# Two-layer graph attention on one core: which engine asks for the odd half tiles of the adjacency

## The chip, the cores and the metric

One core of a Trainium2 chip runs the kernel. The metric is device time in microseconds (us), the median of several executions. One more execution was profiled; its rows are quoted below, and times in them count from its own start.

## The reference, cut to what matters

`x` is 8192 x 128 float32. `adj` is 8192 x 8192 int32, zeros and ones, with about four ones in a row; it is 256 MB and is read once.

```
h = relu(layernorm(x))
# layer 0
hw = h @ W;  e = leaky_relu(hw @ a[:D] + (hw @ a[D:]).T)
x = x + elu(softmax(where(adj > 0, e, -1e12)) @ hw)
h = relu(layernorm(x))
# layer 1
Qn = cos_normalize(h @ Wq.T);  Kn = cos_normalize(h @ Wk.T)
p = softmax(where(adj > 0, Kn @ Qn.T, -9e15)) @ h      # h itself for rows without an edge
x = x + 0.5 * p + 0.5 * h
```

## The kernel before

The 8192 nodes are 64 tiles of 128 rows. The kernel finds the edges of each tile (at most 16 a row, 640 a tile), gathers the neighbours' rows by indirect DMA, and works on edges instead of on the dense matrix. There are three parts.

*The front* (to about 95 us) runs over 16 groups of four tiles: layernorm, projection by `W`, and a store of the projected rows to `rows0` in HBM. Beside its second half the first four half tiles of the adjacency are worked on.

*The stream* (about 110 to 820 us) is a pipeline over steps `s`; stage `n` of it handles tile `s - n`. The adjacency row block of a tile, 128 x 8192 int32, comes as two halves of 128 x 4096 (2 MB each), number `i = 2t + h`, into a ring of three buffers (`wide`, `RING = 3`). A half has two readers, which don't wait for each other:

- TensorE, `spread_bits` (L1050 to L1060): eight matmuls of 512 columns on the low bytes, which pack 16 adjacency columns into a word. They add one to `bits_ready` for each half.
- ScalarE, `add_half` (L935 to L941): one pass over all 4096 columns with a running sum, the number of entries. It adds one to `halves_added`. Two instructions appear in the trace, the ACTIVATE and the read of the accumulator.

VectorE then searches the words for the set bits (stages 1 and 2), turns them into a list of edges (stage 3), GpSimd gathers the rows `G` of the neighbours (stage 4, L819), VectorE computes `z` (L1302) and the logits, ScalarE their exp (`weight`, L972), VectorE the selection matrices `collect` (L1274), TensorE the aggregation (L1112; stage 5). Stages 6 to 8 finish layer 0 (`rd` L1311, `hp` L966, exp of `hmin` L987, the sum into `X` L1290), do the second layernorm and the product with `wqk` (the qkv product, L1104), and store the row block to `rows1` (L740). The norms are squared on ScalarE (L980) and inverted on GpSimd (L860).

No planner sets the order; each engine runs its instructions in the order of its `step` function. ScalarE's order in a step (L950 to L991) is: `row_out`, `hp`, the sum of the even half, `weight`, the distances `away` (`measure`, L921), the norms, the sum of the odd half, the exp of `hmin`, `H`. TensorE's (L1090 to L1122) is: a transpose (L1096), the prefix count (L1100, waits for VectorE's `count` L1356), the qkv product, the matmuls of the even half, the aggregation, the matmuls of the odd half, the edge products (L1120).

SyncE asks for all the halves (L715 to L722): load `i` goes into the buffer of half `i - 3` and so waits until `bits_ready` and `halves_added` both reach `i - 2`. In a step SyncE issues an odd load `2s + 3` (after the even half `2s`), an even load `2s + 4` (after the odd half `2s + 1`), and the store of a row block.

```
715         def load_half(i):
717             if i < 2 * T:
719                 after(sp, bits_ready, i - RING + 1)
720                 after(sp, halves_added, i - RING + 1)
721                 sp.dma_start(wide[:, i % RING], adjv[t][:, h * HALF:(h + 1) * HALF])
```

*Layer 1's attention* (820 us to the end) runs over the edge lists already found; it reads no adjacency.

Of the kernel before, what the change touches and what calls it, by code (L numbers as in the profile page):

```python
# [10 lines left out]
T = N // P  # L11
# [10 lines left out]
HALF = N // 2  # L22
RING = 3
# [78 lines left out]
def build(nc, x, adj, w0, a0, wq, wk, out):  # L102
    ctx = ExitStack()
    with ctx:
# [3 lines left out]
        def sem(name):  # L108
            return ctx.enter_context(nc.semaphore(name))
# [17 lines left out]
        wide = room[:, EARLY * LEFT * ROW:].bitcast(I32).rearrange("p (a n) -> p a n", a=RING)  # L127
# [149 lines left out]
        adj_loaded = [sem(f"adj_loaded{b}") for b in range(RING)]  # L277
        planes_ready = sem("planes_ready")
        halves_added = sem("halves_added")
        bits_ready = sem("bits_ready")  # L280
# [85 lines left out]
        adjv = adj.rearrange("(t p) n -> t p n", p=P)  # L366
# [270 lines left out]
        def after(eng, semaphore, value):  # L637


            if isinstance(value, int):  # L640
                if value > 0:
                    eng.wait_ge(semaphore, value)
            else:
                eng.wait_ge(semaphore, value)
                eng.nop(nofuse=True)

        def steps(eng, lags, step, unroll=2, chain=None, marks=0):


            first = lags + unroll  # L650
            for s in range(first):
                step(s, s % unroll)
            turns = (T - first) // unroll
            if chain:
                start = chain.count
            with eng.Fori(0, turns, 1) as i:
                if chain:
                    chain.repeated(i, start, unroll * marks)
                for n in range(unroll):
                    step(i * unroll + (first + n), n)  # L660
            if chain:
                assert chain.links == unroll * marks, chain.links
                chain.count = start + turns * unroll * marks
            for s in range(T, T + lags):
                step(s, s % unroll)

        def due(s, lag):

            return not isinstance(s, int) or 0 <= s - lag < T
# [34 lines left out]
        @block.sync  # L704
        def _(sp):
            for tile, source in ((w0x[:, 0:D], w0), (wq_sb[:], wq), (wk_sb[:], wk)):
                sp.dma_start(tile, source).then_inc(w_loaded, 16)
            for c in range(2):

                sp.dma_start(a_sb[:, 1 - c:2 - c], a0[c * D:(c + 1) * D, :]).then_inc(w_loaded, 16)  # L710
            for c in range(XLOADS):
                sp.dma_start(X[:, c * CHUNK:(c + 1) * CHUNK, :],
                             xv[:, c * CHUNK:(c + 1) * CHUNK, :]).then_inc(x_loaded[c], 16)

            def load_half(i):  # L715

                if i < 2 * T:
                    t, h = i // 2, i % 2
                    after(sp, bits_ready, i - RING + 1)
                    after(sp, halves_added, i - RING + 1)  # L720
                    sp.dma_start(wide[:, i % RING], adjv[t][:, h * HALF:(h + 1) * HALF]) \
                        .then_inc(adj_loaded[i % RING], 16)  # L722

            def store_h(g, par):
                after(sp, h_staged, g + 1)
                sp.dma_start(table0v[:, bass.ds(g * GROUP, GROUP), :], stage[:, par]) \
                    .then_inc(stored0[par], 16)

            for g in range(GROUPS):
                store_h(g, g % 2)  # L730
                if g % 2 and g // 2 < RING + 4:
                    load_half(g // 2)

            def step(s, par):
                if s > 1:
                    load_half(2 * s + RING)
                    load_half(2 * s + RING + 1)
                if due(s, 8):
                    after(sp, row_staged, s - 8 + 1)
                    sp.dma_start(table1t[s - 8], row_out[:, s % ROWS]).then_inc(stored1[s % ROWS], 16)  # L740
            step(0, 0)
            sp.wait_ge(spare_ready, 2)
            sp.dma_start(rows0[0:1, :], spare0[:]).then_inc(spare_stored, 16)
            sp.dma_start(rows1[0:1, :], spare1[:]).then_inc(spare_stored, 16)
            for s in range(1, T + LAGS):
                step(s, s % 2)
            for r in range(ROWS):
                sp.wait_ge(stored1[r], 16 * T // ROWS)
            sp.wait_ge(flag_ready, 1)
            with sp.If(sp.value_load(flag[0:1, 0:1]) != 0):  # L750
                sp.wait_ge(u_ready, T)
                general_sync(sp)
            with sp.Else():
                def step_b(s, ph):
                    if due(s, 4):
                        after(sp, b_out, s - 4 + 1)
                        sp.dma_start(outv[s - 4], hp[:, ph % 2]).then_inc(b_stored[ph % 2], 16)
                steps(sp, LAGS_B, step_b, DEEP)
                for par in range(2):
                    sp.wait_ge(b_stored[par], 16 * T // 2)  # L760
# [136 lines left out]
        def _(act):  # L897
# [37 lines left out]
            def add_half(t, par, h):  # L935

                i = 2 * t + h
                after(act, adj_loaded[i % RING], i // RING * 16 + 16)
                after(act, halves_added, i)
                nc.scalar.activation(summed_half[:], wide[:, i % RING], ACT.Copy,  # L940
                                     accum_out=entries[:, t, h:h + 1]).then_inc(halves_added, 1)  # L941

            for g in range(FREE, GROUPS):
                both(g, g % 2)
                if g % 2:
                    add_half(g // 4 - FREE // 4, g // 4 % 2, g // 2 % 2)
# [3 lines left out]
            def step(s, par):  # L950
# [17 lines left out]
                if new:  # L968
                    add_half(s, par, 0)
# [13 lines left out]
                if new:  # L983
                    add_half(s, par, 1)
# [563 lines left out]
```

## Time and profile before

| | |
|---|---|
| median of 3 executions | 1169.79 us (1169.4 to 1181.62) |
| the profiled execution | 1172.53 us |
| its span, first to last instruction | 1170.8 us |
| TensorE's granted clock over the span | 0.814 of full speed |
| adjacency loads | 128 of 2 MB, 268 MB of the 325.8 MB moved |

Engines are named PE (TensorE matmuls), PEld (its weight loads), DVE (VectorE), ACT (ScalarE), POOL (GpSimd) and SP (SyncE); a `q` behind the name marks an instruction of its sequencer, as a DMA issue is. `room<-in_adj` is an adjacency load: the ring lies in the tensor `room`. A float32 matmul shows as two instructions. In square brackets stands the idle time of the engine ahead of a row, and what ended it.

### The profile page before, as it was taken

What the parts mean: (1) busy time and instruction counts of PE and PEld (TensorE: products, weight loads), DVE (VectorE), ACT (ScalarE), POOL (GpSimd) and SP (SyncE); (2) the same over time, 40 slices, a digit from 0 to 9 for tenths busy, and PEclk for the clock granted to TensorE, in tenths of its full rate; (3) what the DMA queues carried; (4) which work ended last, traced back from release to release, by engine and by line L of the source; (5) the groups of instructions that cost most, each with busy time, mean ns of one, the idle gap of its engine ahead of it and who ended that gap; (6) DMA issues with size and microseconds to landing.
All of it is one profiled execution on the core that took longest, in us unless ns stands there. A gap on an engine that the chain in (4) does not pass through costs nothing.

```text
span 1170.8 us, 19613 instructions
## 1 busy us (share of the span) xinstructions
PE 837.1 (71%) x4120; PEld 559.1 (48%) x4120; DVE 835.0 (71%) x5643; ACT 855.9 (73%) x1569; POOL 773.5 (66%) x821
## 2 busy tenths in 40 slices
PE   4655777887777877777777867877653667777766
PEld 3442444444444544444444434444523656666665
DVE  6847587777877787877767767687743468787786
ACT  3677788888888888888878878888322457766665
POOL 4542355555555556787777777887777777777774
PEclk9887688878787878888777787878555689999998
DMA  7886999999999999999999999998122233333232
GB/s 219 266 273 273 417 401 413 394 407 389 398 386 401 386 385 380 391 404 400 389 369 384 396 385 383 377 392 328 42 44 57 62 68 74 69 69 70 66 72 53
DMA packets 68722, 325.82 MB, mean 278 GB/s; under 512 B 15760, under 2 KB 40770, under 8 KB 52245
## 3 DMA queue, kind: packets, MB, share of 16 engines
q1 hardware_dynamic: 48148, 285.69, 62.1%
q0 software_dynamic: 20480, 39.16, 13.2%
q8 instruction: 25, 0.41, 0.1%
q14 instruction: 69, 0.56, 0.1%
HBM read 316.08 MB, written 12.85 MB: 281 GB/s over the span
## 4 chain that ended last, share of the span: by engine, by line
POOL 30%; DMA 27%; issue 18%; PE 13%; DVE 8%; ACT 3%; POOLq 0%; SPq 0%; DVEq 0%; ACTq 0%
POOL room L813 18%; DMA room<-in_adj 14%; POOL G L819 9%; DMA G<-rows,gather_at 9%; PE bank L1057 5%; DMA rows<-room 2%; ACT summed_half L940 2%; PE bank L1104 2%; DMA room<-rows,edge_node 2%; POOL rs L848 1%; POOL invs L860 1%; PE bank L1112 1%; PE bank L1149 1%; PE bank L1100 1%; DVE top L1222 1%
## 5 line engine op out<-in xcount | busy, mean ns | idle before, releaser
L940 ACT ACTIVATE summed_half<-room 128x4096 uint8<-128x4096 int32 x128 | 462.5, 3613 | 56.2 <-DMA room<-in_adj 51.2
L819 POOL DMA_INDIRECT G<-rows,gather_at x320 | 329.9, 1031 | 160.1 <-issue 120.1
L813 POOL DMA_INDIRECT room<-rows,edge_node x320 | 314.6, 983 | 97.2 <-issue 90.4
L1057 PE MATMUL bank<-room,planes 128*128 128x512 fp8e5 x1024 | 330.3, 477 | 6.8 <-DMA room<-in_adj 6.7
L1057 PEld LDWEIGHTS bank<-room,planes 128*128 128x128 fp8e5 x1024 | 117.6, 116 | 193.2 <-issue 121.8
L1141 PE MATMUL bank<-H,away 128*128 (+1 forms) x640 | 99.1, 309 | 82.8 <-DVE away L1267 82.8
L921 ACT ACTIVATE away<-edge_mid,neg_mid 128x256 f32<-128x256 f32 (+1 forms) x256 | 127.9, 547 | 16.2 <-DVE neg_mid L1382 8.3
L1141 PEld LDWEIGHTS bank<-H,away 128*128 128x128 f32 x640 | 86.6, 213 | 94.5 <-issue 73.1
L1112 PEld LDWEIGHTS bank<-G,collect 128*128 128x128 f32 x640 | 99.3, 232 | 62.8 <-DVE collect L1274 55.4
L1511 DVE CUSTOM_DVE_ANT_0 room<-bank,room 128x128 f32<-128x128 f32 x320 | 72.8, 287 | 77.0 <-DMA room<-rows,edge_node 68.2
L1112 PE MATMUL bank<-G,collect 128*128 128x130 f32 x640 | 103.6, 319 | 30.0 <-DVE collect L1274 29.8
L1100 PE MATMUL bank<-count,tri 128*128 128x2 f32 x128 | 31.4, 315 | 120.2 <-DVE count L1356 120.2
L1274 DVE TENSOR_SCALAR collect<-lane,edge_row,weight 128x128 f32<-128x128 f32 x320 | 95.2, 358 | 27.0 <-ACT weight L972 26.8
L1009 ACT ACTIVATE room<-room,weight 128x130 f32<-128x130 f32 (+1 forms) x320 | 101.1, 391 | 14.1 <-ACT weight L1005 13.4
L1149 PE MATMUL bank<-room,collect 128*128 128x130 f32 x640 | 97.0, 305 | 7.6 <-issue 2.8
L1149 PEld LDWEIGHTS bank<-room,collect 128*128 128x128 f32 x640 | 87.3, 214 | 15.5 <-issue 13.2
L1267 DVE TENSOR_SCALAR away<-away,reach 128x256 f32<-128x256 f32 (+1 forms) x256 | 89.7, 391 | 6.3 <-issue 3.9
L1104 PE MATMUL bank<-wqk,h2T 128*128 128x384 f32 x128 | 89.0, 791 | 2.8 <-DVE h2T L1339 2.8
L1100 PEld LDWEIGHTS bank<-count,tri 128*128 128x128 f32 x128 | 25.9, 253 | 132.0 <-DVE count L1356 125.5
L1120 PEld LDWEIGHTS bank<-row_info,away 128*128 128x128 f32 x640 | 83.5, 196 | 10.7 <-issue 0.6
L860 POOL TENSOR_TENSOR invs<-n2s,minus_half 128x2 f32<-128x2 f32 x64 | 51.0, 797 | 43.8 <-DVE n2s L1431 43.0
L1120 PE MATMUL bank<-row_info,away 128*128 128x21 f32 x640 | 77.9, 262 | 0.0
(156 smaller groups left out, 1381.3 us busy)
## 6 DMA issues: line engine op xcount, KB each, us to landing
room<-in_adj SPq DMA_DIRECT2D x128, 2048.0 KB, 12.5
G<-rows,gather_at POOLq DMA_INDIRECT x320
room<-rows,edge_node POOLq DMA_INDIRECT x320, 6.5
rows<-room SPq DMA_DIRECT2D x16, 264.0 KB, 6.9
rows<-row_out SPq DMA_DIRECT2D x64, 66.0 KB, 13.2
out_rows<-hp SPq DMA_DIRECT2D x64, 64.0 KB
w0x<-in_w SPq DMA_DIRECT2D x1, 64.0 KB, 1.9
room<-in_wq SPq DMA_DIRECT2D x1, 64.0 KB, 2.1
```

Of the source, the lines that this page charges most:

```text
L813: nc.gpsimd.indirect_dma_start(out=rows, out_offset=None, in_=table, in_offset=bass.IndirectOffsetOnAxis(ap=nodes, axis=0)).then_inc(lande ...
L819: nc.gpsimd.indirect_dma_start(out=G[:, par, c], out_offset=None, in_=rows0, in_offset=bass.IndirectOffsetOnAxis(ap=gather_at[:, par, c:c ...
L921: last = nc.scalar.activation(away[:, par, STARTS[h]:STARTS[h] + WIDTH[h]], edge_mid[:, 0:WIDTH[h]], ACT.Abs, bias=neg_mid[:, t, h:h + 1])
L940: nc.scalar.activation(summed_half[:], wide[:, i % RING], ACT.Copy, accum_out=entries[:, t, h:h + 1]).then_inc(halves_added, 1)
L1009: last = nc.scalar.activation(GW[:, par, c, 0:D + 2], edges_of(s - 2, (ph - 2) % DEEP, c)[:, 0:D + 2], ACT.Copy, scale=weight[:, par, c:c ...
L1057: last = nc.tensor.matmul(words[par], planes[:, h * BITS // 2 + k], low_byte[:, i % RING, k * WORDS:(k + 1) * WORDS], start=(h == 0 and k ...
L1104: nc.tensor.matmul(qku[par], h2T[:], wqk[:].rearrange("p a d -> p (a d)"), start=True, stop=True).then_inc(q_ready, 1)
L1112: last = nc.tensor.matmul(agg[odd], collect[:, odd, c], G[:, odd, c, 0:D + 2], start=(c == 0), stop=(c == CHUNKS - 1))
L1120: last = nc.tensor.matmul(by_edge[par][:, c], spread[:, par, c * P:(c + 1) * P], row_info[:, par], start=True, stop=True)
L1141: last = nc.tensor.matmul(u_edge[odd][c], spread[:, odd, c * P:(c + 1) * P], H[:, s - 1, :], start=True, stop=True)
L1149: last = nc.tensor.matmul(agg[odd], collect[:, odd, c], GW[:, odd, c, 0:D + 2], start=(c == 0), stop=(c == CHUNKS - 1))
L1274: last = nc.vector.tensor_scalar(collect[:, par, c], lane[:], edge_row[:, t, c:c + 1], weight[:, par, c:c + 1], ALU.is_equal, ALU.mult)
```

## The change

The loads with an odd number are no longer issued by SyncE. ScalarE issues load `n = i + 3` on its own DMA queue, right behind its sum of half `i`, for even `i`. It first waits until TensorE too has done with half `i` (`bits_ready`) and until its own sum is written (`halves_added`). The even loads stay with SyncE, as do the waits that guard them. Buffers, sizes and the order of all other instructions are the same. In the front, SyncE keeps loads 0, 1, 2, 4 and 6, and ScalarE takes 3 and 5.

```diff
             for g in range(GROUPS):
                 store_h(g, g % 2)
-                if g % 2 and g // 2 < RING + 4:
+                if g % 2 and g // 2 < RING + 4 and (g // 2 < RING or g // 2 % 2 == 0):
                     load_half(g // 2)
 
             def step(s, par):
                 if s > 1:
-                    load_half(2 * s + RING)
                     load_half(2 * s + RING + 1)
...
                 nc.scalar.activation(summed_half[:], wide[:, i % RING], ACT.Copy,
                                      accum_out=entries[:, t, h:h + 1]).then_inc(halves_added, 1)
+                n = i + RING
+                if n % 2 and n < 2 * T:
+                    act.wait_ge(bits_ready, i + 1)
+                    act.wait_ge(halves_added, i + 1)
+                    act.dma_start(wide[:, n % RING], adjv[n // 2][:, n % 2 * HALF:(n % 2 + 1) * HALF]) \
+                        .then_inc(adj_loaded[n % RING], 16)
```

## Rows read from the trace of the kernel before

**Rows 1.** The page's parts 1 and 2: busy time; GB/s in 40 slices.

```profile
PE 837.1 (71%) x4120; PEld 559.1 (48%) x4120; DVE 835.0 (71%) x5643; ACT 855.9 (73%) x1569; POOL 773.5 (66%) x821
...
GB/s 219 266 273 273 417 401 413 394 407 389 398 386 401 386 385 380 391 404 400 389 369 384 396 385 383 377 392 328 42 44 57 62 68 74 69 69 70 66 72 53
```

**Rows 2.** Stretches: each engine's busy time, then granted clock, DMA share, GB/s.

```profile
110.00:820.00 710.00, 547.57 (x2430) 318.96 (x2430) 530.39 (x3900) 597.98 (x873) 471.65 (x500) 0.80 0.99 390
...
900.00:1171.00 271.00, 187.91 (x1260) 168.37 (x1260) 193.37 (x1135) 169.08 (x505) 198.49 (x202) 0.90 0.30 67
```

**Rows 3.** Timeline of ACT, the sums of halves 8 and 126: start, duration.

```profile
112.02 3.62 ACT L940 ACTIVATE summed_half<-room 128x4096 uint8<-128x4096 int32 x1 [1.14 <-DMA room<-in_adj]
...
810.53 3.62 ACT L940 ACTIVATE summed_half<-room 128x4096 uint8<-128x4096 int32 x1
```

**Rows 4.** Timeline of ACT, even sums of three steps in a row.

```profile
398.74 3.61 ACT L940 ACTIVATE summed_half<-room 128x4096 uint8<-128x4096 int32 x1
402.25 0.19 ACT L940 ACTIVATION_READ_ACCUMULATOR summed_half<-room 128x1 f32 x1
...
410.07 3.61 ACT L940 ACTIVATE summed_half<-room 128x4096 uint8<-128x4096 int32 x1
...
422.32 3.61 ACT L940 ACTIVATE summed_half<-room 128x4096 uint8<-128x4096 int32 x1
```

**Rows 5.** Timeline of DVE, z and count in the same steps.

```profile
409.11 0.17 DVE L1302 TENSOR_TENSOR z<-edge_src,G 128x5 f32<-128x5 f32 x1 [0.82 <-DMA G<-rows,gather_at]
...
411.13 0.17 DVE L1356 SCALAR_TENSOR_TENSOR count<-count 128x1 f32<-128x1 f32 x1
...
421.36 0.17 DVE L1302 TENSOR_TENSOR z<-edge_src,G 128x5 f32<-128x5 f32 x1 [1.73 <-DMA G<-rows,gather_at]
```

**Rows 6.** Groups by line, 110 to 820 us: busy, mean ns, idle before.

```profile
L940 ACT ACTIVATE summed_half<-room 128x4096 uint8<-128x4096 int32 x121 | 437.3, 3614 | 52.1 <-DMA room<-in_adj 51.2
L1057 PE MATMUL bank<-room,planes 128*128 128x512 fp8e5 x960 | 310.7, 478 | 5.8 <-DMA room<-in_adj 5.7
...
L819 POOL DMA_INDIRECT G<-rows,gather_at x299 | 308.0, 1030 | 126.8 <-issue 88.0 <-PE bank L1112 38.8
...
L1104 PE MATMUL bank<-wqk,h2T 128*128 128x384 f32 x112 | 76.5, 779 | 0.0
...
L1302 DVE TENSOR_TENSOR z<-edge_src,G 128x5 f32<-128x5 f32 x59 | 9.6, 163 | 25.4 <-DMA G<-rows,gather_at 25.2
```

**Rows 7.** DMA issues of SP: four from its timeline, then line 721 in all.

```profile
53.84 0.35 SPq L721 DMA_DIRECT2D room<-in_adj  x1
...
74.22 0.35 SPq L721 DMA_DIRECT2D room<-in_adj  x1
...
99.92 35.54 SPq L721 DMA_DIRECT2D room<-in_adj  x8
...
404.55 3.40 SPq L721 DMA_DIRECT2D room<-in_adj  x2
...
L721 SPq DMA_DIRECT2D room<-in_adj x128: 327/328/532, 23.5 to 801.8; - x128
```

**Rows 8.** Timeline of PE in the same steps, and one cold even half.

```profile
400.25 0.89 PE L1104 MATMUL bank<-wqk,h2T 128*128 128x384 f32 x2
400.98 3.53 PE L1057 MATMUL bank<-room,planes 128*128 128x512 fp8e5 x8
...
405.55 1.96 PE L1057 MATMUL bank<-room,planes 128*128 128x512 fp8e5 x8
...
411.80 1.63 PE L1104 MATMUL bank<-wqk,h2T 128*128 128x384 f32 x2
413.21 2.68 PE L1057 MATMUL bank<-room,planes 128*128 128x512 fp8e5 x8
...
472.10 3.62 PE L1057 MATMUL bank<-room,planes 128*128 128x512 fp8e5 x8
```

**Rows 9.** Timeline of ACT in the front: ends of sums 0, 2 and 4.

```profile
52.65 0.19 ACT L940 ACTIVATION_READ_ACCUMULATOR summed_half<-room 128x1 f32 x1
...
72.93 0.19 ACT L940 ACTIVATION_READ_ACCUMULATOR summed_half<-room 128x1 f32 x1
...
94.33 0.19 ACT L940 ACTIVATION_READ_ACCUMULATOR summed_half<-room 128x1 f32 x1
97.00 1.01 ACT L921 ACTIVATE away<-edge_mid,neg_mid 128x256 f32<-128x256 f32 x2 [2.48 <-DVE neg_mid L1382]
97.92 3.60 ACT L940 ACTIVATE summed_half<-room 128x4096 uint8<-128x4096 int32 x1
```

**Rows 10.** Timeline of POOL, the last gather of the tile whose z is at 421.36.

```profile
413.78 1.00 POOL L819 DMA_INDIRECT G<-rows,gather_at  x1 [0.30 <-issue]
```

## The prediction

> **What bounds the kernel now.** I first read the busy shares [rows 1]: no engine is above 73% of the span, so a chain or the DMA sets the pace. The stretches come next [rows 2]. From 110 to 820 us the adjacency streams, with a DMA share of 0.99 at 390 GB/s; everything after 820 us (351 us) contains no adjacency load and no edited line. So the question is the pace of the stream. The sums of the halves give it [rows 3]: half 8 starts at 112.02, half 126 at 810.53, which is 59 node tiles in 698.5 us, or **11.84 us a step** (two halves, 4 MB).
>
> Two things lie close together at this pace. One is the DMA. The other is ScalarE's own loop. I take two neighbouring steps without a wait for adjacency data [rows 4]: the even sum starts at 398.74, 410.07 and 422.32, steps of 11.33 and 12.25 us. In each, VectorE's z waited for the gathers, 0.82 and 1.73 us [rows 5]. What is left is 10.51 and 10.52 us: the loop even sum, weights, distances, norms, odd sum, exp of hmin, VectorE down to rd, hp, even sum. The totals agree: ScalarE waits 51.2 us for adjacency data and z 25.2 us for gathers in this stretch [rows 6], 76.4 us or 1.29 a step, and 11.84 - 1.29 = 10.55. So each step has 1.3 us in which it waits for the DMA, and **a stall on ScalarE is free up to 76.4 us in all**; beyond that the step gets longer by it.
>
> **The change part by part.** *Removed from SyncE:* 63 adjacency issues of 0.328 us with their waits [rows 7]. SyncE issues the odd half's load at 404.55, 0.04 us after TensorE's end of the even half (400.98 + 3.53 = 404.51) [rows 7, 8], and had nothing else to do: it was not late. The even half's load, and the row store behind it, wait for the sum of the odd half as before. Gain: nothing. SyncE never was the path.
>
> *The odd load's start:* its condition is unchanged, both readers of the even half done. The later reader is TensorE, so the load can't start earlier than now; on ScalarE it starts at the same event. Gain: nothing.
>
> *Added to ScalarE:* a wait for TensorE's eight matmuls of the even half, and an issue. The sum with its accumulator read takes 398.74 to 402.44, 3.70 us [rows 4]. TensorE's side depends on its clock [rows 8]. Warm, its matmuls start 400.98 - 398.74 = 2.24 us after the sum starts; cold, 413.21 - 410.07 = 3.14. The qkv product just ahead is 0.89 us warm and 1.63 cold; its mean is 76.5 / 56 = 1.37 [rows 6], so by interpolation the start is 2.24 + 0.90 x (0.48 / 0.74) = 2.82 us behind. The eight matmuls of any half take 310.7 / 120 = 2.59 us in the mean [rows 6]; the odd ones run warm (1.96), which leaves 2 x 2.59 - 1.96 = 3.22 for the even ones. Stall: 2.82 + 3.22 - 3.70 = **2.34 us**. Its ends are warm throughout, 2.24 + 1.96 - 3.70 = 0.50, and cold throughout, 3.14 + 3.62 - 3.70 = 3.06. I take 2.5: the longer step gives TensorE more idle time, so it should lean to the cold end. The trace has no DMA issue on ScalarE. The nearest row is SyncE's, 0.33 us (up to 0.53); GpSimd's issues take 1.03 [rows 6]. It can't gain, as it is an instruction more. I take 0.33. The wait for ScalarE's own sum costs nothing, because TensorE's wait ends later.
>
> Who is behind the wait: on ScalarE the exp of the weights, the distances, the norms, the odd sum, the exp of hmin. VectorE's collect waits for the weights, and TensorE's aggregation, its matmuls of the odd half and the edge products follow it; GpSimd's inverse norms wait for the norms. All move with ScalarE by the same amount, and the loop closes over them, because hp and the next even sum wait for VectorE, which waits for hmin. TensorE's next even half is tied to VectorE's count (411.13 [rows 5]) and so moves too: the stall comes back in each step and doesn't wear off.
>
> *Sum for the stream:* 59 x (2.5 + 0.33) = 167.0 us, less the cover of 76.4, is **+90.6 us**: a step of 10.52 + 2.83 = 13.35 us. This takes it that no wait for the DMA is left. At 13.35 us the share would be 0.99 x 11.84 / 13.35 = 0.88 and the rate 346 GB/s, so the queues run empty between loads.
>
> *The start:* three of the waits fall ahead of that stretch. Half 4's sum ends at 94.52 but its bits only at 99.92, when load 7 goes out [rows 7, 9]; the distances (1.01 us) and the next sum, now at 97.92, then start from 100.25: sum at 101.2, +3.3 us. For halves 0 and 2 the sums end at 52.84 and 73.12 and loads 3 and 5 go out at 53.84 and 74.22 [rows 7, 9]: a stall of 1.0 and 1.1 with the issue behind each, 2.8 us in all, and the waits ScalarE has in this part may hide it: I take half, 1.4, between 0 and 2.8.
>
> *Total:* 90.6 + 3.3 + 1.4 = +95.3. The profiled execution took 1172.53 us (span 1170.8), 2.7 above the median of 1169.79. 1172.5 + 95.3 - 2.7 = **1265 us**.
>
> **What the Trainium skill says.** On the row above the DMA already runs at 0.99 and 390 GB/s from one hardware queue. The Trainium skill ("DMA: Bandwidth & Descriptors", Issuing engines are not separate DMA queues) says that transfers issued from several engines run on the same 16 DMA engines and interleave, so that only the issuer's time is saved: by that rule the second queue is worth 0 and not a gain. The Trainium skill ("TensorE: Matmul & The Clock Gate", HAM oscillation — how this bites in real kernels) has it that idle gaps between bursts put the clock back to half; the rows show 1.2 and 2.4 GHz side by side (the qkv product at 1.63 and 0.89), and by that rule the colder rival below becomes likelier.
>
> **The rivals.**
> *Colder TensorE.* The weights come 0.33 us behind the end of the even half's matmuls then, not some 2.3 ahead of it, so the aggregation starts later and TensorE idles in between. With all even halves cold the stall is 3.06: 59 x 3.39 - 76.4 + 4.7 = +128, **1298 us**. Cold odd halves (3.62 for 1.96) would push the edge products into VectorE's path too, some 0.2 us a step more: 1310. For it: the mean clock is only 0.80 now. Against it: the mean of 3.22 lies well below the cold 3.62.
> *The gathers.* With two load queues in flight, a gather gets a smaller part. Its last one was written at 414.78 and z could go at 421.36 [rows 5, 10], 6.6 us. At 13.35 us z has 13.35 - (414.78 - 409.11) = 7.7 us. It decides from 7.7 on; at half as long again, 9.9, it costs 2.2 us a step, +130 more, **1395**. Against it: the queues are less full.
> *Small stall.* If TensorE mostly starts warm, the stall is 1.2 to 1.8; at 1.5, 59 x 1.83 - 76.4 + 4.7 = +36, **1206 us**.
> *Still bound by the DMA (the other side).* If TensorE stays warm, the loop is 10.52 + 0.50 + 0.33 = 11.35, below 11.84, and the wait only takes the place of waits for the DMA: **1170 us**. It decides at a stall below 11.84 - 10.52 - 0.33 = 0.99 us. For it: the odd halves do run at 1.96. Against it: the waits before them don't shrink, and the two steps shown [rows 8] have 2.07 and 2.12.
> *Faster.* Two queues move more bytes; at the page's best slice, 417 GB/s [rows 1] for 390, with the stall hidden as just said, 698.5 x (1 - 390 / 417) = 45 us less, **1125**. It needs both at once.
>
> **How the numbers follow.** Forecast (1240 to 1285) 0.55; colder 0.15; gathers 0.05; small stall (1185 to 1240) 0.15; DMA-bound, about 1170, 0.07; faster 0.03. Time 1265; range 1210 to 1310, from a stall of 1.6 to cold throughout. A measurement of this kernel can tell about 1%. Slower by over 1%: 0.90, within 1% 0.07, faster 0.03.
>
> **What would show it.** In the profile after, the stream runs from 110 to about 915 us at 13.35 us a step. ScalarE has 60-odd waits for TensorE's L1057 of 2 to 3 us, in front of the DMA issue, and few for the adjacency. DMA share is 0.88 or so, GB/s about 346. The stretch after the stream is unchanged at 351 us. Wrong would be: waits for adjacency data on ScalarE still near 51 us (the DMA bounds), z waits above 25 us (the gathers), stalls under 1 us (TensorE warm), or a DMA issue of ScalarE of other than 0.33 us.

## The result, and the profile after

The changed kernel takes **1268.8 us** (median, 1264.48 to 1269.68) beside 1169.6 for the kernel before: ratio 1.0827, 95% interval 1.0788 to 1.0866. It is slower by 99 us; the forecast was 1265, from 1210 to 1310. The profiled execution took 1268.53 us with a span of 1266.6, where the one before had 1172.53 and 1170.8: 95.8 us more, for +95.3 in the sum. One execution of experiment 5 fell in a slower state of the chip and is left out of its figures. Lines behind ScalarE's new block have moved down by five in the changed kernel (TensorE's even half is L1062, the weights L977); those between the two edits have moved up by one (the sum is L939).

The stretches of the changed kernel: busy time of each engine, then granted clock, DMA share, GB/s.

```profile
110.00:915.00 805.00, 598.68 (x2443) 333.95 (x2442) 532.74 (x3906) 598.04 (x874) 471.53 (x500) 0.78 0.91 343
...
915.00:1267.00 352.00, 226.79 (x1382) 194.33 (x1382) 231.81 (x1385) 190.14 (x581) 260.67 (x267) 0.83 0.26 62
```

ScalarE is busy for 598.04 us in the stream, as before (597.98 [rows 2]); the stream has the same work and is longer. The DMA fell from 390 to 343 GB/s and its share from 0.99 to 0.91, and ScalarE hardly waits for it any more (below), so it no longer bounds. The stretch behind 915 us has 352 us to the end of the span, where the one behind 820 had 351.

The sums of halves 8 and 126 on ScalarE, which answer to [rows 3]:

```profile
112.06 3.62 ACT L939 ACTIVATE summed_half<-room 128x4096 uint8<-128x4096 int32 x1
...
904.56 3.61 ACT L939 ACTIVATE summed_half<-room 128x4096 uint8<-128x4096 int32 x1
```

That is 792.5 us for 59 steps, 13.43 a step for 11.84. The start hasn't moved (112.02 before). So 94.0 of the 95.8 us lie in the stream, and the rest behind half 126 (362.0 us for 360.3).

Where ScalarE waits in the stream (engine and line, what for, us in total, times, longest):

```profile
ACT weight L977 <- PE bank L1062: 165.3, 56, 5.0
ACT hp L971 <- DVE rd L1316: 34.4, 57, 2.5
ACT summed_half L939 <- DMA room<-in_adj: 4.5, 3, 3.2
```

The first row is new. It is the idle time between the even sum and the weights, the wait for TensorE and the issue together. The third was 51.2 us [rows 6]. The second shrank too; in the kernel before (110 to 820 us) it was

```profile
ACT hp L966 <- DVE rd L1311: 55.3, 57, 2.9
```

That wait shrinks because the gathers' wait on VectorE, which stands ahead of `rd`, fell from 25.2 us [rows 6] to 3.6 (below): 21.6 us less there, 20.9 here. The balance in the forecast's terms: 165.3 - (51.2 - 4.5) - (25.2 - 3.6) = 97.0 us, for 94.0 measured. In ScalarE's own idle time it is 165.3 - 46.7 - (55.3 - 34.4) = 97.7, less 4.3 for `H` behind GpSimd (5.2 before, 0.9 now): 93.4.

VectorE's waits in the stream:

```profile
DVE collect L1279 <- ACT weight L977: 146.4, 58, 3.8
...
DVE h2T L1344 <- PE bank L1101: 39.9, 51, 2.3
...
DVE z L1307 <- DMA G<-rows,gather_at: 3.6, 4, 1.1
```

`collect` waits for the weights that stand behind ScalarE's wait. The second row wasn't forecast: `h2T` waits for TensorE's transpose. One step shows why. ScalarE:

```profile
510.85 3.61 ACT L939 ACTIVATE summed_half<-room 128x4096 uint8<-128x4096 int32 x1
514.35 0.19 ACT L939 ACTIVATION_READ_ACCUMULATOR summed_half<-room 128x1 f32 x1
517.49 0.33 ACTq L945 DMA_DIRECT2D room<-in_adj  x1
517.87 0.21 ACT L977 ACTIVATE weight<-logit 128x5 f32<-128x5 f32 x1 [3.33 <-PE bank L1062]
...
524.71 3.61 ACT L939 ACTIVATE summed_half<-room 128x4096 uint8<-128x4096 int32 x1
```

and TensorE beside it:

```profile
512.97 0.38 PE L1105 MATMUL bank<-count,tri 128*128 128x2 f32 x2 [1.08 <-DVE count L1361]
513.21 0.89 PE L1109 MATMUL bank<-wqk,h2T 128*128 128x384 f32 x2
513.94 3.52 PE L1062 MATMUL bank<-room,planes 128*128 128x512 fp8e5 x8
519.77 1.53 PE L1117 MATMUL bank<-G,collect 128*128 128x130 f32 x10 [2.31 <-DVE collect L1279]
521.10 3.47 PE L1062 MATMUL bank<-room,planes 128*128 128x512 fp8e5 x8
524.41 1.19 PE L1125 MATMUL bank<-row_info,away 128*128 128x21 f32 x10
525.44 0.31 PE L1101 MATMUL bank<-ident,row_out 128*128 128x128 f32 x1
```

The sum ends at 514.54, TensorE's even half at 517.46; the issue follows 0.03 us behind and takes 0.33; the weights run 3.33 us late. TensorE then idles 2.31 us, and its odd half takes 3.47 us, at 1.2 GHz, where it took 1.96 at 2.4 [rows 8]. The edge products and the transpose behind it end at 525.75, a microsecond after the next even sum has begun; `h2T`, `count` and the next even half follow late. The next stall is longer by that: over the stream TensorE's even half starts 3.16 us behind ScalarE's sum on the mean, where it was 2.52 in the kernel before.

### The profile page after: what moved, and what is told of

Read it like the earlier page. It is cut to its first block, busy times and chain, and to the rows that moved or that the text cites. A ratio compares the mean times of both kernels' runs of the same rounds, so it can differ in the third digit from the quotient of the medians.

```text
span 1266.6 us, 19613 instructions
## 1 busy us (share of the span) xinstructions
PE 888.8 (70%) x4120; PEld 573.0 (45%) x4120; DVE 836.2 (66%) x5643; ACT 854.7 (67%) x1569; POOL 776.5 (61%) x821
## 4 chain that ended last, share of the span: by engine, by line
PE 46%; POOL 17%; DVE 15%; issue 9%; DMA 6%; ACT 4%; ACTq 2%; POOLq 0%; SPq 0%; DVEq 0%
PE bank L1062 24%; POOL room L812 14%; PE bank L1117 8%; DVE collect L1279 6%; PE bank L1109 5%; PE bank L1125 4%; DMA G<-rows,gather_at 2%; DMA room<-rows,edge_node 2%; POOL G L818 2%; DVE top L1227 2%; ACT summed_half L939 2%; PE bank L1105 2%; DMA room<-in_adj 2%; ACTq L945 1%; DVE h2T L1344 1%
## 5 line engine op out<-in xcount | busy, mean ns | idle before, releaser
L939 ACT ACTIVATE summed_half<-room 128x4096 uint8<-128x4096 int32 x128 | 461.7, 3607 | 8.1 <-DMA room<-in_adj 4.5
L1062 PE MATMUL bank<-room,planes 128*128 128x512 fp8e5 x1024 | 371.4, 525 | 3.6 <-DMA room<-in_adj 3.6
L1062 PEld LDWEIGHTS bank<-room,planes 128*128 128x128 fp8e5 x1024 | 131.2, 129 | 216.1 <-issue 172.8
L1117 PE MATMUL bank<-G,collect 128*128 128x130 f32 x640 | 126.4, 365 | 144.6 <-DVE collect L1279 144.6
L1117 PEld LDWEIGHTS bank<-G,collect 128*128 128x128 f32 x640 | 108.6, 258 | 187.5 <-DVE collect L1279 187.5
L859 POOL TENSOR_TENSOR invs<-n2s,minus_half 128x2 f32<-128x2 f32 x64 | 55.2, 863 | 144.7 <-DVE n2s L1436 144.4
L977 ACT ACTIVATE weight<-logit 128x5 f32<-128x5 f32 x64 | 13.3, 208 | 167.1 <-PE bank L1062 165.3
L1125 PEld LDWEIGHTS bank<-row_info,away 128*128 128x128 f32 x640 | 87.1, 202 | 16.9 <-issue 5.5
L1109 PE MATMUL bank<-wqk,h2T 128*128 128x384 f32 x128 | 79.4, 713 | 2.8 <-DVE h2T L1344 2.8
L1105 PE MATMUL bank<-count,tri 128*128 128x2 f32 x128 | 27.1, 281 | 76.2 <-DVE count L1361 76.2
```

The costliest lines, as they stand in the source:

```text
L1062: last = nc.tensor.matmul(words[par], planes[:, h * BITS // 2 + k], low_byte[:, i % RING, k * WORDS:(k + 1) * WORDS], start=(h == 0 and k ...
L1109: nc.tensor.matmul(qku[par], h2T[:], wqk[:].rearrange("p a d -> p (a d)"), start=True, stop=True).then_inc(q_ready, 1)
L1117: last = nc.tensor.matmul(agg[odd], collect[:, odd, c], G[:, odd, c, 0:D + 2], start=(c == 0), stop=(c == CHUNKS - 1))
L1125: last = nc.tensor.matmul(by_edge[par][:, c], spread[:, par, c * P:(c + 1) * P], row_info[:, par], start=True, stop=True)
```

## The experiments

Times are medians; a ratio is to the kernel before on the same chip. The experiments ran on several chips, so what an edit takes off the changed kernel is the difference of two ratios, times 1170 us.

**1. The wait alone.** SyncE keeps all loads.

```diff
                                      accum_out=entries[:, t, h:h + 1]).then_inc(halves_added, 1)
+                if i % 2 == 0 and i + RING < 2 * T:
+                    act.wait_ge(bits_ready, i + 1)
```

> The kernel before with one thing added: ScalarE waits for TensorE's matmuls of the even half right behind its own sum of it. SyncE still asks for every half. Theory (the wait stands in ScalarE's loop, 59 steps): the changed kernel less its 63 issues, 1268.8 - 59 x 0.38 = about 1246 us, with some 142 us of ScalarE idle until TensorE's L1057. Rival (ScalarE's issue, or a second queue beside SyncE's, is what costs): about 1170 us, as both are absent here.

1242.8 us, 1.0629 (1.0599 to 1.0660). From its waits in the stream:

```profile
ACT weight L974 <- PE bank L1059: 146.2, 57, 3.1
...
ACT summed_half L940 <- DMA room<-in_adj: 5.4, 4, 1.8
```

The wait is three quarters of the loss, with no second queue and no issue on ScalarE. The rest, 0.0198 of 1169.6 us = 23 us, fits 59 issues of 0.38 us (517.49 to 517.87 above) = 22. No run has the second queue without the issue, so that the rest is the issue is a sum that fits, not a thing shown by itself.

**2. The issue alone.** A small load, into a tile that nothing reads, at the same place.

```diff
+                if i % 2 == 0 and i + RING < 2 * T:
+                    after(act, small_loaded, i // 2 * 16)
+                    act.dma_start(small[:], w0[:, 0:4]).then_inc(small_loaded, 16)
```

> The kernel before with ScalarE issuing a small load (128 rows of 16 bytes into a spare tile) at the place of the change, without the wait for TensorE; its only wait is for its own small load of the step before. Theory: the issue adds 0.33 to 0.38 us to a loop of 10.52 us that has 1.3 us of cover, so 1168 to 1178 us. Rival (an issue on ScalarE costs more than its own row, by draining the engine or by the shared descriptor generator): over 1185 us.

1173.0 us, 1.0041 (1.0022 to 1.0061). The issue costs 0.4% while ScalarE has waits for data to give up. The difference above suggests that it costs its full time once the stall has used them up.

**3. Roles swapped,** in the changed kernel. ScalarE asks for the even loads behind its odd sum, SyncE for the odd ones (in the front too).

```diff
-                    load_half(2 * s + RING + 1)
+                    load_half(2 * s + RING)
...
-                if n % 2 and n < 2 * T:
+                if n % 2 == 0 and n < 2 * T:
```

> The roles swapped: SyncE asks for the odd loads, ScalarE for the even ones, behind its sum of the odd half, where it waits for TensorE's matmuls of that half. Both queues are in use as in the changed kernel. In the kernel before those matmuls end 0.1 us behind ScalarE's odd sum on the mean, so theory: a loop of 10.52 + 0.38 + about 0.5 = 11.4 us, below the DMA's 11.84, and 1165 to 1185 us; a little more if the odd half's matmuls turn cold. Rival (two load queues interleave and the stream moves fewer bytes): 1230 us or more, with waits for adjacency data on ScalarE. Rival (two queues move more bytes): under 1155 us.

1198.0 us, 1.0234 (1.0162 to 1.0306). The large loss is gone, so it doesn't come from ScalarE's queue as such. But it lies 13 us above the theory's range, and ScalarE waits 56.0 us for adjacency data (110 to 850 us) in only 30 waits of up to 4.6 us. Experiments 8 to 10 take this up.

**4. The same wait and issue behind the norms,** in the changed kernel.

```diff
                     last.then_inc(norms_ready, 1)
                 if new:
+                    ask(2 * s)
                     add_half(s, par, 1)
```

(`ask` holds the changed kernel's wait and issue; they no longer stand in `add_half`.)

> The changed kernel with ScalarE's wait and issue 1.5 us further down its order in the stream: behind the weights, the distances and the norms, ahead of the odd sum. The weights no longer stand behind the wait. Theory: of a stall of 2.4 us 1.5 lie beside this work, 0.9 are left, the loop is 10.52 + 0.38 + 0.9 = 11.8 us, 1170 to 1195 us. Rival (what costs is that the odd load is on ScalarE's queue, wherever it is asked for): about 1269 us.

1208.2 us, 1.0333 (1.0275 to 1.0391). Moving the pair by 1.5 us of ScalarE's work takes 58 us off. It is 13 above the range too: 75.1 us of waits for TensorE are left (110 to 850 us), and 31.8 for the adjacency.

**5. TensorE's product behind the even half,** in the changed kernel.

```diff
+                if new:
+                    spread_bits(s, par, 0)
                 if due(s, 8):
                     after(pe, fT_ready, s - 8 + 1)
                     nc.tensor.matmul(qku[par], h2T[:], ...
-                if new:
-                    spread_bits(s, par, 0)
```

> The changed kernel with one thing moved on TensorE: the qkv product stands behind the matmuls of the even half instead of ahead of them. They then end some 1.2 us earlier (66.3 us / 56 in the changed kernel), the product is out of ScalarE's wait, and the norms that need it come 1.5 us behind the wait anyway. Theory (the stall is how far TensorE's even half ends behind ScalarE's sum): 59 x 1.2 = 71 us less, 1190 to 1215 us. Rival (the wait's length doesn't depend on TensorE's order, it is the handover or the queue): 1269 us.

1205.3 us, 1.0282 (1.0228 to 1.0336), 64 us less. The wait follows TensorE's order: 66.5 us are left (110 to 840 us). The time falls by less than the wait did, in part because `z` waits 27.2 us for gathers again.

**6. Filler on TensorE,** in the changed kernel, while it waits for `collect`.

```diff
+FILL = 6
...
                 if due(s, 5):
+                    after(pe, hp_ready, s - 7 + 1)
+                    if new:
+                        for k in range(FILL):
+                            nc.tensor.matmul(bank[2 + odd][:, 130:482], planes[:, k],
+                                             planes[:].rearrange("p k q -> p (k q)")[:, 0:352],
+                                             start=True, stop=True)
                     after(pe, collect_ready, s - 5 + 1)
-                    after(pe, hp_ready, s - 7 + 1)
```

> The changed kernel with six more matmuls a step on TensorE (fp8, 352 columns, results unused, into the free columns of the bank of the coming aggregation), in the 2.3 us in which it waits for collect. Theory (the longer step and this gap leave TensorE cold, and the cold odd half makes the next stall longer): the clock rises from 0.78, the odd halves' matmuls fall from 2.98 us towards 1.97, the stall from 2.4 to between 0.5 and 1.5, 1190 to 1235 us. Rival (TensorE's clock is no part of it; the stall is set by the order): 1265 to 1275 us; if the six run cold, 1.8 us, they still fit the gap.

1233.5 us, 1.0531 (1.0495 to 1.0567). Its stretch from 110 to 820 us:

```profile
110.00:820.00 710.00, 527.12 (x2572) 302.10 (x2570) 486.50 (x3602) 550.61 (x803) 431.97 (x454) 0.89 0.95 363
```

The clock is 0.89 for 0.78. The odd halves take 1.99 us for 2.98, the stall is 1.57 for 2.41 (means over the 59 steps of each trace), and VectorE no longer waits for the transpose. The even halves stay at 2.91 us for 2.92, but start 2.32 us behind the sum for 3.16. More work on TensorE made the kernel 35 us faster; that share of the loss was its clock, at the odd halves. The Trainium skill ("TensorE: Matmul & The Clock Gate", HAM oscillation — how this bites in real kernels) has idle gaps put the clock to half. The two traces agree: 0.78 with the gap ahead of the odd half, 0.89 with it filled.

**7. The odd load late, on SyncE,** in the kernel before.

```diff
                 if s > 1:
+                    after(sp, halves_added, min(2 * s + 2, 2 * T))
                     load_half(2 * s + RING)
```

> The kernel before with SyncE asking for the odd load only when ScalarE's sum of the odd half has ended, some 3 us later than now, together with the even load. All on SyncE's queue. Theory: the load asked for before is in flight until 5 us after that, so the queue never runs empty and the odd load still lands in time: 1165 to 1180 us. Rival (the early start of the odd load matters to the stream): 1190 us or more.

1203.9 us, 1.0283 (1.0238 to 1.0329): a miss. ScalarE waits 93.7 us for the adjacency (110 to 840 us). I had overlooked that with both loads asked for at once the two before them were asked for at once too. Those are 4 MB, some 10.8 us at 390 GB/s, of a step of 11.84, and the gathers take most of the rest: as I read it, next to nothing is left in the queue when the next pair is asked for. The DMA share agrees, 0.96 for 0.99; no run tests it by itself.

**8. Two queues without a stall.** The changed kernel with `ask(2 * s)` at the end of ScalarE's step.

> The changed kernel with ScalarE's wait and issue at the very end of its step, about 1 us behind its odd sum. TensorE has long been done there, so no stall is left; the two loads start at nearly the same time, on two queues. Theory A (only the stall costs): a loop of 10.52 + 0.38 = 10.9 us, bound by the DMA, 1168 to 1182 us. Theory B (two queues share the DMA engines, so both loads land at the end of some 11 us where in one queue the odd one would land after 5.5 us; the odd one is needed after 10.5): ScalarE waits 1 us or more for the adjacency in most odd halves, 1190 to 1240 us, above the run with SyncE asking late for both.

1210.9 us, 1.0333 (1.0291 to 1.0375). It lies in theory B's range, but the interval overlaps that of experiment 7, so what is shown is the cost of the late load; sharing isn't told apart here. It took a pair with staggered loads and one timing. In experiment 9 SyncE asks for the odd loads and ScalarE for the even ones at the end of its step (`ask(2 * s + 1)`); in experiment 10, in the kernel before, SyncE asks for both, and for the even ones at that same time:

```diff
+                    if due(s, 8) and 2 * s + RING + 1 < 2 * T:
+                        after(sp, u_ready, s - 8 + 1)
                     load_half(2 * s + RING + 1)
```

**9.** 

> SyncE asks for the odd loads at the event of the kernel before, ScalarE for the even ones at the end of its step, about 0.9 us behind its odd sum, where no wait for TensorE is left. Two queues, staggered as in the kernel before. Theory (sharing the DMA engines between two load queues costs nothing, a stall does): the same as the run beside it with one queue, within 1%, 1168 to 1190 us. Rival (in two queues the older load no longer goes first, so it lands later): 15 us or more above the run with one queue, with fewer but longer waits for the adjacency at ScalarE's odd sum.

**10.** 

> The kernel before with SyncE asking for the even load only when ScalarE's H of the step is done, about 0.9 us behind its odd sum: the timing of the run beside it, but in one queue. The odd load asked for 3 us later cost 35 us. Theory (the queue still has most of a load in it at that time): 1168 to 1182 us. Rival (each us of a later load costs its share): 1182 to 1195 us.

Two queues: 1188.8 us, 1.0192 (1.0121 to 1.0264). One queue: 1170.7 us, 1.0015 (0.9982 to 1.0048). ScalarE's waits for data, from 110 to 820 us, two queues first:

```profile
ACT summed_half L939 <- DMA room<-in_adj: 86.5, 38, 4.1
```

```profile
ACT summed_half L942 <- DMA room<-in_adj: 47.9, 58, 2.7
```

The bytes are the same and the time of asking nearly so, and the run with one more queue takes 18 us more, in fewer and longer waits. The two queues made 383 GB/s at a DMA share of 0.99, the one 389 at 0.98. The Trainium skill ("DMA: Bandwidth & Descriptors", Queues, rings and completion order) says that each DMA engine goes round between the queues that have work. By that the older load shares with the younger. The landings in the traces agree. From its issue to its last completion an odd load took 12.4 us with two queues and 11.7 with one, the even load behind it 11.7 and 12.9 (means from 112 to 800 us). The even load, asked for some 4.6 us later in both runs, landed 3.9 us behind the odd one with two queues and 5.7 with one. So the younger load gains and the older loses, and the older is the one that ScalarE needs next.

One thing besides the queue differs in this pair: in experiment 9 ScalarE also carries the issue, which alone costs 0.4% (experiment 2), and it still waits for TensorE there 14 times, 13.4 us in all with the issues among them:

```profile
ACT row_out L969 <- PE bank L1067: 9.2, 12, 2.2
ACT hp L974 <- PE bank L1067: 4.2, 2, 3.4
```

So the 18 us are the queue's and ScalarE's part together. The landings and the full DMA share at a lower rate show that the queue has one; no run tells its size apart.

**11. The product behind the even half, in the kernel before.**

> The kernel before with the qkv product behind the even half's matmuls, the edit that took 61 us from the changed kernel. Here no engine but SyncE waits for these matmuls, the odd load is asked for some 1.4 us earlier. Theory (the kernel before is bound by the DMA in the stream): 1160 to 1175 us, no difference beyond 1%. Rival (an earlier odd load gains as a later one lost): 1140 to 1158 us.

1185.7 us, 1.0139 (1.0107 to 1.0170): slower, which neither theory had. The even half's matmuls end 1.29 us behind ScalarE's sum on the mean, where it was 1.92, so the odd load is asked for earlier, by 0.6 us and not 1.4. But a new wait stands on ScalarE:

```profile
ACT unread L980 <- PE bank L1106: 77.6, 54, 1.9
```

Its norms now wait for the moved product, and the waits for the adjacency shrink to 12.0 us, those of z to 9.5. The balance in the forecast's terms, 77.6 - (51.2 - 12.0) - (25.2 - 9.5) = 22.7 us, is 7 us above the 15.7 by which its span is longer. In ScalarE's own idle time it is 77.6 - 39.2 - 17.7 (`hp` waits 37.6 for 55.3) - 4.0 (`H` 1.2 for 5.2) = 16.7.

## Why the prediction was right, and where it wasn't

*The place and the size of the loss.* The forecast was a stall in ScalarE's loop of 167.0 us with the issues; the trace has 165.3. Experiment 1 shows that the wait makes three quarters of the loss, 2 that the issue alone doesn't make it, 4 and 5 that the stall is as long as TensorE's even half ends late, wherever one shortens it. The removed issues on SyncE and the unchanged start of the odd load bring nothing, as forecast: ScalarE issues at TensorE's end plus 0.03 us, SyncE at plus 0.04.

*The cover.* 76.4 us were put in, all waits for the DMA gone; 68.3 went. That makes the sum 8 us too low.

*How the stall comes about: the step that was off.* It took the odd halves as warm, 1.96 us, and put the lean to the cold end on the even ones (2.5 us of stall for 2.34). The trace has it the other way. These are means over 59 steps, in us:

| | put in | kernel before | changed kernel |
|---|---|---|---|
| even matmuls start, behind the start of the sum | 2.82 | 2.52 | 3.16 |
| even matmuls take | 3.22 | 3.11 | 2.92 |
| odd matmuls take | 1.96 | 2.06 | 2.98 |
| their end behind the end of the even sum, where later | 2.34, then 2.5 | 1.97 | 2.41 |

So the forecast began 0.37 us too high and let the stall grow by 0.16 where it grew by 0.44. The interpolation by the product's clock gave a start 0.30 us later than the trace of the kernel before has. What lengthened the stall was not colder even halves but colder odd ones: they delay transpose, `h2T` and `count` (39.9 us on VectorE). That is a piece of the "colder" rival, which named the odd halves but sent them through the edge products; VectorE's wait for those is 3.3 us. The stall, 2.41 us beside 2.5, came out near the forecast with both of its terms wrong, and that is luck. The issue took 0.38 us of ScalarE's time a step for 0.33. Experiment 6 shows the clock's part, 35 us.

*The total.* 95.8 us for 95.3 is closer than the terms are: the stream was 3.4 us above the sum, the front 4.7 below it, the rest 1.8 above. These errors cancel by luck.

*The front.* +4.7 us was put in, 0.04 came. Half 0's matmuls ran from 49.56 to 51.52, ahead of the sum's end at 52.62, so there was no stall. Half 4 did stall, 92.96 to 98.09, but the sum behind it moved only from 97.92 to 99.39, and the waits for adjacency data ahead of half 8 (1.14 us in [rows 3], none now) took that up. Behind the stream 1.8 us were added that the sum had at 0.

*The DMA.* 343 GB/s (346 forecast), share 0.91 (0.88): a full share would be 377 GB/s by that, an estimate, where it was 394 in the kernel before. This kernel doesn't feel the second queue, as it waits only 4.5 us for the adjacency.

*The rivals.* "Still bound by the DMA" had its threshold at a stall of 0.99 us. Experiment 3 has an odd-half stall of 0.34 us and lands 29 us above the kernel before, so below that threshold there is a cost that the forecast put at nothing (18 us in experiments 9 and 10, ScalarE's part included). The prediction has the second queue at a worth of 0 by the Trainium skill ("DMA: Bandwidth & Descriptors", Issuing engines are not separate DMA queues), by which only the issuer's time is saved. It holds for the changed kernel, which the DMA no longer bounds; where the DMA bounds, the runs differ from it, and they decide. "Faster" assumed a gain, and no run shows one. The gathers' rival fell: z waits 3.6 us.

Left open: which part of the 18 us is the queue's and which that of ScalarE's issue and waits in experiment 9. None of the runs beats the kernel before.

## What to carry to other kernels

Who issues a transfer must wait for all readers of its buffer. Put that wait on an engine with a loop of its own, and the loop inherits the slowest reader; before moving it, compare where the two readers end, step by step. Count how much waiting that engine can give up, for this is all that a new stall gets free: here 68 us of 165. An engine that is made to idle may come back at half its clock and lengthen the very stall that idled it. And where loads are needed in order and the DMA bounds, two queues can let a younger load delay an older one.

## What the runs showed of the hardware

- A second queue of loads, issued by ScalarE and timed as the single one, cost 1.8% where the DMA bounds (1.0192 beside 1.0015), ScalarE's issue included. The older load landed 0.7 us later, the younger 1.1 us earlier.
- A 2 MB load issued by ScalarE held its sequencer for 0.33 us, as on SyncE; the next ACTIVATE came 0.38 us behind the issue's start.
- Six matmuls of no use in each step raised the granted clock from 0.78 to 0.89 and took 35 us off (1.0531 for 1.0827).
